# Last batch of a fused decoder layer: logits on TensorE, earlier table rows, powers before gathers, other buffers for the late experts

## The chip, the cores and the metric

The kernel runs on one core of one Trainium2 chip. Its time is the device time of one launch in microseconds (us). Five engines work at once, each in the order of its own queue: PE (matmuls), DVE (vector), ACT (scalar), POOL and SP (which only issues DMAs here). They wait for each other by semaphores.

## What is computed

One decoder layer over x of 8 batches with 256 tokens of 512 channels, all in float32:

```python
x = x + _L0_attn_ref(_layernorm(x), w_qkv, w_out)            # 16 heads, causal
x = x + _L0_xattn_ref(_layernorm(x), mask, ctx, ctx, wq, wk, wv, wo)
x = x + _L0_ffn_ref(_layernorm(x), wg, W, b)

def _L0_ffn_ref(x, wg, W, b):
    logits = xt @ wg                                         # 2048 tokens, 8 experts
    probs = softmax(logits); idx = argmax(probs); gate = probs[idx]
    return gate * (xt @ W[idx].T + b[idx])
```

Every token thus goes through one expert of eight, a 512x512 matrix. In the cross attention the keys are the 256 context rows and the batch's own 256 rows.

## The kernel before

Float32 products are made in three passes: each operand is split into a high part (ACT copies it to fp32r) and a low part (operand minus high part, a DVE or POOL subtraction), and `three_pass` (line 61) multiplies high by high, low by high, high by low.

**Three stages.** Self attention runs first (up to about 342 us). Cross attention (`cross_attention`) follows, batch by batch, and then `Products`, the experts' products over blocks of 128 tokens.

**A batch of the cross attention** is a list of jobs in `ORDER`, each of one PSUM bank: X (transposes of normalized rows), s (scores), q, p (transposes of the probabilities), o (probabilities by values), k, y (output), v. X, q, k and v are made one batch ahead, so the last batch, B-1 = 7, has none of them: its list is `LAST` (s0 s1 p0 p1 o0 to o3 y0 y1 Y0 l0 Y1 l1). PE does the matmuls of the list in order, ACT the high parts and the exponentials, DVE the maxima, low parts and `add_output`. Batch 0 and batch 6 are written out, batches 1 to 5 are a loop (on PE batches 1 to 6).

**Logits.** In batches 0 to 6 DVE computes each logit by a dot product (`dot`, line 1602): the 512 normalized channels of 128 tokens by one column of wg, which a DMA has spread over all partitions into `bias_sb`; 16 dots a batch. `DOTS` and `LAST_DOTS` place them behind jobs. In the last batch PE does it: Y0 and Y1 transpose the normalized rows (line 1457), DVE moves them to SBUF (`move_rows`), l0 and l1 multiply by wg (line 1505), DVE moves the 8 logits a token (`move_logits`).

**Routing.** `choose` picks the expert of each token, `count` (PE) and `place_tokens` (DVE) rank the tokens, `gates` gives the gate, and POOL writes token number and gate into a table in DRAM, sorted by expert (`store_entries`, line 890). Routing of a batch runs in the next batch, for batch 7 in the products. After batch 6, `known_blocks` (DVE) works out the first KNOWN = 7 blocks of 128 entries that are complete.

**Blocks.** There are 23. For each, SP reads the block's place from SBUF and fetches the 128 table rows (`entries`, line 1030), a copy turns token numbers into gather numbers (line 1050, POOL, for the first four; ACT, line 1822, later), POOL gathers the rows x and normalized x of these tokens (line 1042) into one of six places, two in each of the three `stage` buffers, PE transposes them (line 1856) and multiplies by the expert's weights, DVE adds bias, gate and residual (lines 1911, 1915), POOL scatters the result.

**Expert weights.** `ExpertWeights.BUFFER` says where each of the eight experts lands before it is split: (0, 1, 0, 1, 2, 3, 4, 2), with 0 to 2 the `stage` buffers, 3 the first half of `bias_sb`, 4 the two buffers `xin` and `xn`. A buffer is loaded again when its former expert is split, and the gathers of a `stage` buffer wait for its last expert. Low parts are made in the order of the experts, by POOL (0, 1, 2) and DVE (3 to 7) (line 1109), high parts by ACT (line 1097).

## Time and profile before

| | |
|---|---|
| median of 3 runs | 753.01 us (752.57 to 753.04) |
| the profiled execution's own time | 752.73 us |
| its span (first to last instruction) | 751.0 us |
| PE, DVE, ACT, POOL busy | 665.8, 560.9, 307.7, 323.4 us |
| mean granted TensorE clock | 0.954 of full |

Busy times are sums over the whole span; a matmul's duration includes the drain of its pipeline, so that spacings between starts tell more than durations. In views by time, "xN" is a number of instructions merged in one row, with the start of the first; square brackets give the idle time of the engine before them and what ended it.

### The profile page before, as it was taken

The page shows a single profiled execution, that of the slowest core. Times are in us where ns is not written, and L with a number is a line of the kernel's source. Part 1 is how long each engine was busy: PE and PEld are TensorE (multiplying, and loading weights), DVE is VectorE, ACT ScalarE, POOL GpSimd, SP SyncE. Part 2 cuts the span into 40 slices and gives each one's busy share as a digit, 9 for nine tenths or more (in the row PEclk, how much of TensorE's full clock was granted, in tenths as well). Part 3 has the DMA queues.
Part 4 walks back from the last instruction along what each step waited for, and adds up shares of the span by engine and source line. Part 5 has one row for each costly group of instructions (what it writes and reads, how often), then busy time and mean ns, then how long its engine had stood idle before and what let it go on. Part 6 is the DMA issues. An engine that isn't in the chain of part 4 may idle for free.

```text
span 751.0 us, 19013 instructions
## 1 busy us (share of the span) xinstructions
PE 665.8 (89%) x5872; PEld 588.7 (78%) x5873; DVE 560.9 (75%) x1683; ACT 307.7 (41%) x986; POOL 323.4 (43%) x551
## 2 busy tenths in 40 slices
PE   4768999999999989899999999999999927569994
PEld 4657898989898879788989899898989826448883
DVE  4667788888888878764788888887979887555663
ACT  3445655656666666643232323232324323112220
POOL 4377757575757686832302010101013531335652
PEclk9889999999999999999999999999999968579998
DMA  6486875656556556836723342516040771646520
GB/s 251 134 169 121 136 141 112 147 115 150 130 125 146 117 127 123 188 72 232 289 76 127 42 142 25 146 22 155 12 140 0 193 228 33 202 124 208 168 94 14
DMA packets 143050, 97.21 MB, mean 129 GB/s; under 512 B 110750, under 2 KB 114974, under 8 KB 142624
## 3 DMA queue, kind: packets, MB, share of 16 engines
q1 hardware_dynamic: 137344, 84.10, 45.9%
q0 software_dynamic: 5664, 12.61, 5.5%
q8 instruction: 19, 0.31, 0.2%
q14 instruction: 23, 0.19, 0.1%
HBM read 58.24 MB, written 18.77 MB: 103 GB/s over the span
## 4 chain that ended last, share of the span: by engine, by line
PE 34%; DVE 7%; issue 6%; POOL 3%; DMA 2%; ACT 1%; DVEq 0%; SPq 0%; POOLq 0%; ACTq 0%
PE b_bank L61 31%; DVE w_lo L1551 1%; PE b_bank L1856 1%; DMA bias_sb<-in_wo 1%; DVE w_lo L1109 1%; PE b_bank L1457 1%; DVE b_unwanted L1602 1%; POOL w_lo L1109 1%; POOL w_lo L1344 1%; DMA stage<-x2n,k_gather_no 1%; DMA k_tab<-slots 1%; DVE b_smax L1567 1%; PE b_bank L1505 0%; ACT w_hi L1385 0%; ACT w_hi L1395 0%
## 5 line engine op out<-in xcount | busy, mean ns | idle before, releaser
L509 ACT ACTIVATE prob<-prob,shift 128x128 f32<-128x128 f32 (+1 forms) x256 | 114.6, 449 | 116.0 <-POOL shift L420 115.7
L61 PE MATMUL b_bank<-w_hi 128*128 128x256 f32 (+1 forms) x528 | 107.5, 326 | 4.0 <-DVE w_lo L1551 4.0
L61 PE MATMUL a_job<-w_hi 128*128 128x256 f32 (+1 forms) x488 | 95.0, 318 | 15.7 <-DVE w_lo L712 7.3
L1385 ACT CAST w_hi<-b_bank 128x256 fp32r<-128x256 f32 (+1 forms) x128 | 52.9, 450 | 127.1 <-PE b_bank L61 114.9
L61 PE MATMUL b_bank<-w_lo,w_hi 128*128 128x256 f32 (+1 forms) x528 | 104.4, 320 | 0.0
L61 PE MATMUL b_bank<-w_hi,w_lo 128*128 128x256 f32 (+1 forms) x528 | 104.4, 320 | 0.0
L733 DVE CUSTOM_DVE_ANT_0 prob<-a_s,mask 128x128 f32<-128x128 f32 (+1 forms) x256 | 79.7, 348 | 30.4 <-PE a_s L609 30.2
L61 PEld LDWEIGHTS a_job<-w_hi 128*128 128x128 f32 x488 | 71.7, 196 | 25.5 <-DVE w_lo L712 7.9
L61 PEld LDWEIGHTS b_bank<-w_hi 128*128 128x128 f32 x528 | 81.9, 193 | 12.4 <-DVE w_lo L1551 5.9
L741 DVE TENSOR_TENSOR p_part<-prob,p_part 128x384 f16<-128x384 f32 x128 | 78.2, 611 | 13.2 <-POOL p_part L427 11.6
L61 PEld LDWEIGHTS b_bank<-w_lo,w_hi 128*128 128x128 f32 x528 | 82.4, 192 | 7.1
L61 PE MATMUL a_job<-w_lo,w_hi 128*128 128x256 f32 (+1 forms) x488 | 87.9, 303 | 0.0
L61 PEld LDWEIGHTS b_bank<-w_hi,w_lo 128*128 128x128 f32 x528 | 82.4, 193 | 6.9
L61 PE MATMUL a_job<-w_hi,w_lo 128*128 128x256 f32 (+1 forms) x488 | 87.3, 302 | 0.0
L1602 DVE CUSTOM_DVE_ANT_0 b_unwanted<-xn_sb,bias_sb 128x512 bf16<-128x512 f32 x112 | 82.0, 755 | 3.4 <-issue 1.3
L420 POOL TENSOR_SCALAR shift<-nmax 128x2 f32<-128x2 f32 x128 | 44.2, 345 | 84.9 <-DVE nmax L733 80.6
L1551 DVE TENSOR_TENSOR w_lo<-b_bank,w_hi 128x256 fp32r<-128x256 f32 (+1 forms) x128 | 62.7, 511 | 21.4 <-ACT w_hi L1385 21.2
L61 PEld LDWEIGHTS a_job<-w_lo,w_hi 128*128 128x128 f32 x488 | 72.5, 196 | 3.0
L61 PEld LDWEIGHTS a_job<-w_hi,w_lo 128*128 128x128 f32 x488 | 72.4, 195 | 2.8
L427 POOL CAST p_part<-prob 128x384 f16<-128x384 f32 x128 | 64.3, 503 | 12.3 <-DMA pt<-p_part 3.6
L712 DVE TENSOR_TENSOR w_lo<-a_job,w_hi 128x256 fp32r<-128x256 f32 (+1 forms) x92 | 43.2, 477 | 18.5 <-ACT w_hi L496 18.1
L509 ACT ACTIVATION_READ_ACCUMULATOR prob<-prob,shift 128x1 f32 x256 | 48.1, 188 | 0.0
(191 smaller groups left out, 1117.0 us busy)
## 6 DMA issues: line engine op xcount, KB each, us to landing
stage<-in_w SPq DMA_DIRECT2D x6, 1024.0 KB, 11.6
xin<-in_x SPq DMA_DIRECT2D x8, 512.0 KB, 4.0
xr<-in_x SPq DMA_DIRECT2D x8, 512.0 KB, 3.8
x<-xr SPq DMA_DIRECT2D x8, 512.0 KB, 3.2
xin<-x SPq DMA_DIRECT2D x8, 512.0 KB, 9.0
stage<-in_ctx_t SPq DMA_DIRECT2D x8, 512.0 KB, 3.6
stage<-in_ctx SPq DMA_DIRECT2D x8, 512.0 KB, 4.8
xr<-x SPq DMA_DIRECT2D x8, 512.0 KB
```

Of the source, the lines that this page charges most:

```text
L61: ins = pe_matmul(out, a, b, start=first and i == 0, stop=last and i == len(steps) - 1)
L420: nc.gpsimd.tensor_scalar(shift[:, e, :], nmax[:, e, :], LN_UNIT, None, ALU.add).then_inc(shift_done, 1)
L427: nc.gpsimd.tensor_copy(p_part[:, t % NPROB, 0, :], prob[:, t % NPROB, :]).then_inc(p_hi_done, 1)
L509: a = nc.scalar.activation(prob[:, e % NPROB, cols], prob[:, e % NPROB, cols], ACT.Exp, scale=-1.0, bias=shift[:, e, q:q + 1], accum_out=r ...
L712: nc.vector.tensor_tensor(lo, src, hi, ALU.subtract).then_inc(job_ev, 1)
L733: m = nc.vector.tensor_tensor_reduce(out=prob[:, s % NPROB, cols], in0=s_ps[s % HG][:, q, 0:P * (q + 1)], in1=mask[:, P * (1 - q):], scale ...
L741: nc.vector.tensor_tensor(p_part[:, t % NPROB, 1, :], prob[:, t % NPROB, :], p_part[:, t % NPROB, 0, :], ALU.subtract).then_inc(p_done, 1)
L1109: engine.tensor_tensor(lo[:, c, :], part[:, c - chunks.start, :], hi[:, c, :].bitcast(F32), ALU.subtract)\
L1344: nc.gpsimd.tensor_tensor(wt_lo["o"], wo_raw, wt_hi["o"].bitcast(F32), ALU.subtract).then_inc(wo_split, 1)
L1385: nc.scalar.copy(hi, src).then_inc(job_hi, 1)
L1551: nc.vector.tensor_tensor(lo, src, hi.bitcast(F32), ALU.subtract).then_inc(job_ev, 1)
L1602: nc.vector.tensor_tensor_reduce(out=unwanted[:, i % 2, :], in0=xn3_sb[:, t, :], in1=wg_all[:, e, :], scale=1.0, scalar=0.0, op0=ALU.mult, ...
```

## The change

Seven edits:

- Logits of batches 0 to 6 go to PE: Y0, Y1, l0, l1 join `ORDER`, the dots, the spread copy of wg and its load go away. The seven PSUM banks are now used in turn.
- `ctx_t_lo` moves from behind y0 to behind s1 on DVE.
- `BUFFER` becomes (0, 1, 0, 1, 2, 3, 0, 4): expert 5 goes to `bias_sb`, which is free from the start, 6 to `stage` 0, 7 to `xin` and `xn`. Block places take the `stage` buffers in the order 1, 2, 0 (`PLACES`).
- The low part of expert 2 goes from POOL to DVE, between the scores of the last batch; the other low parts shift by some pieces.
- SP asks for the table rows of the first four blocks, then stores batch 7, loads the last half of the bias, and asks for blocks 4 to 6.
- POOL does both powers of the last batch (`rstd_tile`) ahead of the first gather.
- The gather numbers of the first four blocks are copied by ACT.

```diff
-        ORDER = ("X0 X1 s0 s1 q0 q1 p0 p1 q2 q3 o0 o1 o2 o3 k0 y0 y1 k1 k2 k3 v0 v1").split()
+        ORDER = ("X0 X1 s0 s1 q0 q1 p0 p1 q2 q3 o0 o1 o2 o3 k0 y0 y1 k1 k2 k3 v0 Y0 Y1 v1 l0 l1").split()
...
-    BUFFER = (0, 1, 0, 1, 2, 3, 4, 2)
+    BUFFER = (0, 1, 0, 1, 2, 3, 0, 4)
...
+    def first_numbers(self, nc, act):
+        for k in range(self.AHEAD):
+            act.wait_ge(self.tab_in[k], 16)
+            nc.scalar.copy(self.gather_no[:, k, :], self.tab[:, k, 0:1]).then_inc(self.first_no_done, 1)
+
     def first_gather(self, nc, pool, tick, experts, k):
         if k % (self.RX // STAGED) == 0:
-            experts.wait_split(pool, experts.last_in(k // (self.RX // STAGED)))
-        pool.wait_ge(self.tab_in[k], 16)
-        nc.gpsimd.tensor_copy(self.gather_no[:, k, :], self.tab[:, k, 0:1]).then_inc(self.first_no_done, 1)
+            experts.wait_split(pool, experts.last_in(self.PLACES[k // (self.RX // STAGED)]))
...
             sp.wait_ge(wo_split, 2)
-            sp.dma_start(bias_sb[:], bass.AP(tensor=wg_t.tensor, offset=wg_t.offset, ap=[[0, P], [1, E * D]]))\
-                .then_inc(wg_all_in, 16)
+            experts.load(sp, w, 5)
+            load_bias(1)
...
             sp.wait_ge(job_ev, ev_at("X1", B - 2))
-            experts.load(sp, w, 6)
+            experts.load(sp, w, 7)
             batch(B - 2, True, False)
-            experts.load(sp, w, 3)
-            sp.wait_ge(dots_done, (B - 1) * TB * E)
-            experts.load(sp, w, 5)
-            load_bias(1)
-            experts.load(sp, w, 7)
+            for e in (3, 6):
+                experts.load(sp, w, e)
             sp.wait_ge(blocks.known_done, 2)
             sp.wait_ge(routing.entries_in, 16 * TB * (B - 1))
-            for k in range(Blocks.KNOWN):
+            for k in range(Blocks.AHEAD):
                 blocks.entries(sp, routing.table, 0, k)
+            batch(B - 1, False, False)
             experts.wait_split(sp, 5)
             load_bias(0)
-            batch(B - 1, False, False)
+            for k in range(Blocks.AHEAD, Blocks.KNOWN):
+                blocks.entries(sp, routing.table, 0, k)
...
             experts.low(nc.gpsimd, 1)
-            experts.low(nc.gpsimd, 2)
...
             rstd_tile(0)
+            rstd_tile(1)
             blocks.first_gather(nc, pool, tick_pool, experts, 0)
-            rstd_tile(1)
...
             experts.high(nc, act, 7)
+            blocks.first_numbers(nc, act)
             products.act(act)
...
-                dve.wait_ge(dots_done, n * TB * E)
+                dve.wait_ge(job_ev, ev_at("l1", n - 1))
                 dve.sem_inc(tick, 1)
                 routing.choose(nc, dve, n - 1)
+                experts.low(nc.vector, 2, (0, 1))
                 scores_max("s0", n)
+                experts.low(nc.vector, 2, (2, 3))
                 scores_max("s1", n)
...
+                experts.low(nc.vector, 3)
                 lo_part("o0", n)
-                experts.low(nc.vector, 3, (0, 1))
                 lo_part("o1", n)
-                experts.low(nc.vector, 3, (2, 3))
...
-        LOWS = {0: (6, (2, 3)), 2: (7, (0, 1)), 3: (7, (2, 3))}
+        LOWS = {0: (6, (0, 1)), 1: (6, (2, 3)), 2: (7, (0, 1)), 3: (7, (2, 3))}
```

What moves, by the order of the instructions. First PE at the end of a loop's batch, from the end of v0 (`w_hi` and `w_lo` hold weights and operands alike, `b_bank` is a PSUM bank). Before, from v0's last pass on (the last row is the next batch):

```order
L61 MATMUL b_bank<-w_hi,w_lo 128x512 x4
L1442 REGISTER_ALU
L61 MATMUL b_bank<-w_hi 128x512 x4
L61 MATMUL b_bank<-w_lo,w_hi 128x512 x4
L61 MATMUL b_bank<-w_hi,w_lo 128x512 x4
L1516 REGISTER_ALU
L1516 COMPARE_AND_BRANCH
L61 MATMUL b_bank<-w_hi 128x512 x4
```

Now, from Y0 on:

```order
L1435 MATMUL b_bank<-ident,xn_sb 128x128 x4
L1420 REGISTER_ALU
L1435 MATMUL b_bank<-ident,xn_sb 128x128 x4
L1420 REGISTER_ALU
L61 MATMUL b_bank<-w_hi 128x512 x4
L61 MATMUL b_bank<-w_lo,w_hi 128x512 x4
L61 MATMUL b_bank<-w_hi,w_lo 128x512 x4
L1420 REGISTER_ALU
L1482 REGISTER_ALU
L1487 MATMUL b_bank<-b_wg,b_prob 128x8 x4
L1420 REGISTER_ALU
L1487 MATMUL b_bank<-b_wg,b_prob 128x8 x4
```

Between v0 and v1 stand the eight transposes of the normalized rows, and behind v1 the eight matmuls by wg, of eight columns each.

Next DVE at the seam between batch 6 and batch 7, up to the scores' maxima (L1602 is a dot, L832 to L843 is `choose`, L1567 and L1548 are the maxima). Before:

```order
L1602 ISA b_unwanted,r_logits<-xn_sb,bias_sb 128x512
L1602 ISA r_logits 128x1
L832 TENSOR_REDUCE r_lmax<-r_logits 128x2
L834 TENSOR_TENSOR r_diff<-r_logits,r_lmax 128x16
L835 TENSOR_TENSOR r_eq<-r_logits,r_lmax 128x16
L838 TENSOR_TENSOR r_eq<-r_eq,r_rank 128x16
L841 TENSOR_REDUCE r_best<-r_eq 128x2
L843 TENSOR_TENSOR r_onehot<-r_eq,r_best 128x16
L1567 TENSOR_REDUCE b_smax<-b_bank 128x1
L1569 TENSOR_SCALAR b_nmax<-b_smax 128x1
L1567 TENSOR_REDUCE b_smax<-b_bank 128x1
```

Now:

```order
L1569 COPY r_logits<-b_bank 128x8 x2
L832 TENSOR_REDUCE r_lmax<-r_logits 128x2
L834 TENSOR_TENSOR r_diff<-r_logits,r_lmax 128x16
L835 TENSOR_TENSOR r_eq<-r_logits,r_lmax 128x16
L838 TENSOR_TENSOR r_eq<-r_eq,r_rank 128x16
L841 TENSOR_REDUCE r_best<-r_eq 128x2
L843 TENSOR_TENSOR r_onehot<-r_eq,r_best 128x16
L1113 TENSOR_TENSOR w_lo<-stage,w_hi 128x512 x2
L1548 TENSOR_REDUCE b_smax<-b_bank 128x1
L1550 TENSOR_SCALAR b_nmax<-b_smax 128x1
L1113 TENSOR_TENSOR w_lo<-stage,w_hi 128x512 x2
L1548 TENSOR_REDUCE b_smax<-b_bank 128x1
```

The dots are gone, and the four pieces of expert 2's low part stand ahead of the two maxima.

Last SP's queue behind the table rows that it asks for first (L1030 and L1032; `in_bias` is the bias, `x2n` takes the rows of the last batch). Before, the end of the seven rows asked for:

```order
L1027 ISA x2
L1030 ISA
L1030 DMA k_tab<-slots 128x2
L1260 DMA bias_sb<-in_bias 128x2048
L1292 DMA x2n<-x_sb 128x2x512
L1296 DMA x2n<-xn_sb 128x2x512
L1027 TENSOR_LOAD k_at_i
L1027 ISA x2
```

Now, the end of the four:

```order
L1029 ISA x2
L1032 ISA
L1032 DMA k_tab<-slots 128x2
L1270 DMA x2n<-x_sb 128x2x512
L1274 DMA x2n<-xn_sb 128x2x512
L1238 DMA bias_sb<-in_bias 128x2048
L1029 TENSOR_LOAD k_at_i
L1029 ISA x2
L1032 ISA
```

The stores and the bias load now come ahead of the rows of blocks 4 to 6.

## Rows read from the trace of the kernel before

**Rows 1.** The page: the span and PE.

```profile
span 751.0 us, 19013 instructions
...
PE 665.8 (89%) x5872; PEld 588.7 (78%) x5873; DVE 560.9 (75%) x1683; ACT 307.7 (41%) x986; POOL 323.4 (43%) x551
```

**Rows 2.** Windows: busy time (instructions) of PE, PEld, DVE, ACT, POOL; PEclk, DMA.

```profile
488.10:524.30 36.20, 35.88 (x240) 32.71 (x238) 30.42 (x86) 10.76 (x25) 4.11 (x6) 1.00 0.36 90
...
602.60:614.80 12.20, 0.31 (x6) 0.21 (x5) 11.77 (x29) 1.04 (x4) 5.81 (x5) 0.68 0.75 201
618.20:620.90 2.70, 2.68 (x12) 2.70 (x13) 0.89 (x7) 2.70 (x2) 0.89 (x1) 0.50 0.20 85
```

**Rows 3.** Timeline of PE, X0 and X1 of batch 6: start, duration, what.

```profile
560.33 1.03 PE L1457 MATMUL b_bank<-ident,xn 128*128 128x128 f32 x8
561.12 1.17 PE L61 MATMUL b_bank<-w_hi 128*128 128x512 f32 x4
```

**Rows 4.** Timeline of PE, l0 and Y1 of the last batch.

```profile
644.82 1.84 PE L1505 MATMUL b_bank<-b_wg,b_prob 128*128 128x8 f32 x8 [5.94 <-DVE b_prob L1583]
646.52 1.09 PE L1457 MATMUL b_bank<-ident,xn_sb 128*128 128x128 f32 x4
```

**Rows 5.** Timeline of PE, end of q3 and start of o0, batch 5.

```profile
536.60 0.64 PE L61 MATMUL b_bank<-w_hi,w_lo 128*128 128x256 f32 x4
537.56 0.74 PE L61 MATMUL b_bank<-w_hi 128*128 128x256 f32 x4 [0.32 <-DVE w_lo L1551]
```

**Rows 6.** Timeline of the seam: last scores, dots, low pieces, p0, o0, y0.

```profile
594.01 13.58 POOL L1109 TENSOR_TENSOR w_lo<-stage,w_hi 128x512 fp32r<-128x512 f32 x8
...
601.54 1.07 PE L61 MATMUL b_bank<-w_hi,w_lo 128*128 128x512 f32 x4
...
611.12 0.68 DVE L1602 CUSTOM_DVE_ANT_0 b_unwanted<-xn_sb,bias_sb 128x512 bf16<-128x512 f32 x1
...
614.83 1.94 PE L1478 MATMUL b_bank<-ident,b_prob 128*128 128x128 f32 x8 [1.43 <-ACT b_prob L1402]
...
617.29 3.71 ACT L1097 CAST w_hi<-stage 128x2048 fp32r<-128x2048 f32 x2
...
618.22 1.19 PE L61 MATMUL b_bank<-w_hi 128*128 128x256 f32 x4 [1.45 <-DVE w_lo L1551]
...
621.90 0.68 DVE L1109 TENSOR_TENSOR w_lo<-stage,w_hi 128x512 fp32r<-128x512 f32 x1
...
627.91 1.17 PE L61 MATMUL b_bank<-w_hi,c_xt_hi 128*128 128x512 f32 x4 [1.12 <-DVE c_xt_lo L1551]
```

**Rows 7.** Timeline of SP's queue: the table rows asked for.

```profile
636.25 7.44 SPq L1030 DMA_DIRECT2D k_tab<-slots  x7
...
667.40 11.45 SPq L1030 DMA_DIRECT2D k_tab<-slots  x9
```

**Rows 8.** The page: loads of an expert, KB each, us to landing.

```profile
stage<-in_w SPq DMA_DIRECT2D x6, 1024.0 KB, 11.6
```

**Rows 9.** Timeline of the tail: powers, first product, fifth gather, its rows.

```profile
643.58 0.54 DVE L1655 TENSOR_SCALAR xn_sb<-x_sb,b_mv,b_rstd 128x512 f32<-128x512 f32 x1 [5.33 <-POOL b_rstd L1368]
...
654.86 2.07 PE L61 MATMUL b_bank<-w_hi,c_xt_hi 128*128 x4 [1.77 <-DVE c_xt_lo L1921]
...
668.06 1.37 POOL L1042 DMA_INDIRECT stage<-x2n,k_gather_no  x1 [10.64 <-DVE w_lo L1109]
...
672.87 1.11 PE L1856 MATMUL b_bank<-ident,stage 128*128 128x128 f32 x4 [6.69 <-DMA stage<-x2n,k_gather_no]
674.60 1.64 PE L61 MATMUL b_bank<-w_hi,c_xt_hi 128*128 x3 [0.62 <-issue]
```

**Rows 10.** Chain of waits: the first table row, then blocks in the loop.

```profile
636.25 4.24 DMA k_tab<-slots
...
679.53 0.44 PE b_bank L1856 x4
682.78 0.44 PE b_bank L1856 x4
```

More of the change, by code:

```diff
@@ L910 @@
     KNOWN = -(-((B - 1) * S - E * (P - 1)) // P)
+    PLACES = (1, 2, 0)
     REST = COUNT + LOOK - KNOWN
@@ L1116, in last_in, with cross_attention @@
         return max(e for e in range(E) if self.BUFFER[e] == b)
-def cross_attention(nc, ident, routing, blocks, products, x1, x1_out, x1_last_out, ctx, ctx_t, wo, wg, wg_t,
+def cross_attention(nc, ident, routing, blocks, products, x1, x1_out, x1_last_out, ctx, ctx_t, wo, wg,
                     x2n, x2n_out, xin, xr, xn, x2_sb, xn3_sb, bias, bias_sb, bias_in, stage, w, experts):
@@ L1429, in wait_bank @@
             def wait_bank(j, n):
-                same = [i for i in order(n)[:order(n).index(j)] if number(i, n) == number(j, n)]
-                if same:
-                    last, of = same[-1], n
+                before = order(n).index(j) - RING
+                if before >= 0:
+                    last, of = order(n)[before], n
                 elif isinstance(n, int) and n < 1:
@@ L1437, in wait_bank @@
                     of = n - 1
-                    last = [i for i in order(of) if number(i, of) == number(j, n)][-1]
+                    there = len(order(of))
+                    last = order(of)[max(i for i in range(there) if i % RING == before + RING)]
                 if last[0] == "s":
@@ L1614, in batch @@
                         routing.gates(nc, dve, n - 1)
-                    if j == "k1":
-                        wait(dve, xn3_out, 16 * n)
-                        dve.wait_ge(ln3_rstd, n + 1)
-                        norm_apply(1, xn3_sb, x2_sb, xn3_ready)
-                    own, before = dots_behind(j, n)
-                    for i in own:
-                        dot(i, n)
-                    for i in before:
-                        dot(i, n - 1)
                     if j == "k0" and has_routing(n):
                         routing.place_tokens(nc, dve, n - 1)
-                    if j == "y0":
+                    if j == "s1":
                         ctx_t_lo(n + 1)
@@ L1679, in last_batch @@
                 tile_stats(0, n)
-                experts.low(nc.vector, 4, (2, 3))
                 add_output("y1", n)
@@ L1694, in last_batch @@
                 routing.choose(nc, dve, n)
-                experts.low(nc.vector, 6, (0, 1))
+                experts.low(nc.vector, 5, (2, 3))
                 routing.gates(nc, dve, n)
@@ L1932, in dve, with program @@
         finish(0, BLOCKS - 1)
-def program(nc, x, ctx, ctx_t, w_qkv, w_out, wq, wk, wv, wo, wg, wg_t, w, bias, out):
+def program(nc, x, ctx, ctx_t, w_qkv, w_out, wq, wk, wv, wo, wg, w, bias, out):
     with ExitStack() as cx:
@@ L1956, in program @@
         products = Products(nc, cx, ident, routing, blocks, experts, x2n_out, bias_sb, bias_in, out)
-        cross_attention(nc, ident, routing, blocks, products, x1, x1_out, x1_last_out, ctx, ctx_t, wo, wg, wg_t,
+        cross_attention(nc, ident, routing, blocks, products, x1, x1_out, x1_last_out, ctx, ctx_t, wo, wg,
                         x2n, x2n_out, xin, xr, xn, x2_sb, xn3_sb, bias, bias_sb, bias_in, stage, w, experts)
```

59 lines of the change are left out of this document (18 added, 41 removed).

## The prediction

> **What bounds the kernel now.** I read the page first: over the span of 751.0 us PE is busy 89% [rows 1]. Such a share is a mean over stages, so the windows come next. In a middle batch of the cross attention PE is busy 35.88 of 36.20 us at full clock [rows 2]: there PE sets the time, and whatever is added to PE is paid in full. The second row there is the opposite, the seam before the last batch: 12.2 us with 0.31 us of PE. The chain of waits and the timeline tell what happens at the seam and behind it, so I split the kernel into seven equal PE-bound batches (X0 of batch 0 starts at about 343, of batch 6 at 560.33) and a tail after 602.6, in which PE mostly waits.
>
> **What the seven batches pay.** The change takes 16 dot products a batch off DVE and puts Y0, Y1, l0, l1 on PE. Y0 and Y1 are together eight transposes, as X0 and X1 are, and these take 561.12 - 560.33 = 0.79 us at full clock [rows 3]. l0 and l1 are 16 recorded matmuls, two for each of the eight; the only ones in the trace ran at half clock, eight in 1.84 us, 0.23 us each [rows 4]. Their cost at full clock isn't shown, so I bound it. From above: 0.23 each, 3.7 us a batch. From below: 0.099 us each, which is what one transpose with the same 128x128 weight load takes [rows 3], 1.6 us a batch. A matmul with eight columns can hardly be anything but its weight load, and the transposes halve with the clock (four took 1.09 us at the half clock [rows 4], eight 1.03 at the full one [rows 3], both with the last one's drain). I take 1.6. Together 2.4 us a batch, 16.7 us for batches 0 to 6 (the last batch had these jobs already); at 0.23 it would be 31.4.
>
> The Trainium skill (TensorE: Matmul & The Clock Gate, LDWEIGHTS) prices a weight load by its columns over 1.2, without a factor for the clock: 107 ns for 128. By it the logits would cost 1.7 instead of 1.6 us a batch, 0.9 us in all; the sum here doesn't use it.
>
> Something comes back. In each middle batch PE waits once, before o0, for the low part of p1: four matmuls take 0.48 us of it at a time, the last four before o0 began at 536.60, so o0 could begin at 537.08 and began at 537.56 [rows 5], 0.48 us late. DVE is late there because dots stand between the score maxima and the low parts. Without them, and with the low part of ctx_t in place of some of them, DVE should reach that low part about 0.7 us earlier, so the wait goes: 0.45 us in six batches, 2.7 us. Cover for the new jobs: Y0 needs xn3, which DVE has ready about 2 us before PE gets there (k1, k2, k3 and v0 lie between); l0 needs Y1 moved, which v1's 2.7 us cover with some 0.5 us to spare; the next s0 needs v1 evacuated, covered by l0, l1, X0 and X1. If those margins fail, PE waits in every batch. Batches: **+14.0 us**; s1 of the last batch ends at about 616.4 instead of 602.6.
>
> **The seam.** Before, DVE runs the last dots until 611.7, stretched to 1.7 us each while POOL makes low parts of experts 1 and 2 (eight in 13.58 us, 1.70 each [rows 6]); a dot beside no POOL work takes 0.68 [rows 6]. Only then come the first maximum, the exponentials, p0 at 614.83 and o0 at 618.22 [rows 6]: 15.6 us from PE's last score matmul (602.6) to o0. Now the logits of batch 6 are there when s0 starts. DVE chooses and does half of expert 2 while PE runs s0, the maximum of s0, the other half (two pieces each time, 0.68 us a piece at most [rows 6]), the maximum of s1; p0 can follow s1 at once, p1 waits for the second exponential, and o0 comes about 4.0 us after s1. **-11.6 us**; o0 at about 620.5, later than before by 2.3. The gap is short, so I let the clock stay at its high level; before, the p and o jobs ran at the low one (0.50 granted in the third row of [rows 2]).
>
> **From o0 to y0.** Before 627.91 - 618.22 = 9.7 us [rows 6]. At full clock the four o jobs take 5.8 us, and DVE's last low part 0.6 more. But expert 3 gets in the way: its load starts when POOL has done expert 1, about 5 us before s1 ends, so at 611.4; loads of 1 MB take about 10 to 11.6 us to land (11.6 in the middle of six [rows 8]), 621.4 to 623. ACT casts experts 3 and 4 (3.71 us [rows 6]) ahead of o0's high part, and DVE does all four pieces of expert 3 ahead of o0's low part. So y0 starts 8 us after o0, between 6.5 and 10. **-1.7 us** (from -3.2 to +0.3).
>
> **From y0 to the first product.** Before 654.86 - 627.91 = 26.95 us [rows 6, 9]. In it DVE waited 5.33 us for the second power [rows 9]: POOL had it queued behind the first gather, which waited for its table row, asked for at 636.25 [rows 7] behind the load of expert 7, and landed 4.24 us later [rows 10]. Now both powers are ahead of the gathers. Next in line is DVE itself: moves, known blocks, and four low pieces before its last choice; then table rows, whose gathers are due 2 us before PE wants them. ACT's copies of numbers replace POOL's 0.2 us casts and cost nothing: the rows land after ACT's last expert, and POOL would have waited anyway. **-5.4 us** (from -7.2, if l0 and l1 run at full clock, to -3).
>
> **From the first product to the loop.** Before, product 3 starts at 674.60, 19.7 us after product 0 [rows 9]. PE waited 6.69 us for gather 4, which POOL held back 10.64 us until DVE had done expert 7, since experts 4 and 7 shared its buffer [rows 9]. Now gathers 4 and 5 want the buffer of experts 0, 2, 6, and expert 6 is done one product earlier, some 3 us after product 0 starts: its rows land at +7.6, PE wants them at +11.3. So the wait goes with its 0.6 us of issue, and the clock doesn't fall behind it: that first product took 679.53 - 674.60 = 4.9 us against 2.8, with 3.24 us a block afterwards [rows 9, 10]. **-9.4 us**. Next late are the rows that need the last batch's entries, asked for at 667.40 [rows 7], 12.5 us after product 0. Row 7 lands at +16.8, its gather at +22, and PE wants it at about +21.5: **+0.7 us** (0 to 4). The 16 remaining blocks are PE-bound and stay.
>
> **Sum.** 14.0 - 11.6 - 1.7 - 5.4 - 9.4 + 0.7 = -13.4 us against the profiled execution's own 752.73 us: 739.3 us. The median of the runs is 753.01, so the execution stands 0.3 below it, which I leave aside. A measurement of this kernel can tell about 0.2% (1.5 us) from no change.
>
> **Rivals.**
> - *Loads and rows bind the tail* (chance 0.2). Expert 3 lands late, DVE's pieces are passed on to o3, y0 starts 10 us or more after o0 (+2), and block 7's row is late by the whole 4 us (+3). For: a load's landing in this trace is 11.6 us in the middle [rows 8], and SP's entries for blocks 4 to 6 now come behind the bias load. Against: gathers have slack where I count. 739.3 + 5 = 744.3.
> - *The clock stays high through the tail* (0.1). From y0 to the first product PE works with shorter pauses than before, and the half-clock logits and products shrink: 1.8 us at l0 and l1, 2 us at product 0. For: the idle stretches become short. Against: PE still has under half its time filled there. 735.5.
> - *PE's logits don't get cheaper with the clock* (0.07). One mechanism: the 16 small matmuls of each batch cost 0.23 us each at full clock too. Then 7 x 2.1 = 14.7 us more, and 754.0, slower than before. It decides the sign once a batch's four new jobs cost more than 2.4 + 13.4 / 7 = 4.3 us. For: this is the only price the trace has for them. Against: transposes with the same weight load cost 0.099.
> - *The dots had cover and DVE is late anyway* (0.05): l0 waits for Y1's move by 0.7 us in each of seven batches. 744.
>
> **How the numbers follow.** My forecast has 0.58. Its own bounds (o0 to y0 1.5 each way, y0 to product 2, block 7 up to 3) give 736 to 743.5; taking in most of the first, second and fourth rival makes it 734.5 to 745.5, and leaves out the slower one and the far ends. Faster by over 0.2% needs under 751.5: all but the third rival and a stacking of mishaps, 0.92. Within 0.2% 0.03, slower 0.05.
>
> **What would show it.** Right: a middle batch of 38.1 us (X0 to X0) with PE idle under 0.1 at o0; 16 logits matmuls about 0.1 us apart; no 12 us hole but one of 2 us before p1; y0 at about 628.5, the first product at 650, product 3 at 662.5; no wait of POOL for DVE before gather 4. Wrong: a batch of 39 or more, PE waiting for Y1's move, ACT waiting for the load of expert 3 by more than 3 us, or PE waiting for a gather between blocks 4 and 9.

## The result, and the profile after

The changed kernel takes 748.04 us (median of 5 runs, 745.21 to 750.7) against 752.99 (751.65 to 753.04) for the kernel before on the same chip: ratio 0.9939, 95% interval 0.9923 to 0.9954. That is faster by 5 us, where 13.7 below the median of 753.01 were forecast; the time lies above the upper end of the range, 745.5. The profiled execution took 748.04 us with a span of 746.3.

The page of the profile after, span and busy time. Against [rows 1] PE has 14.7 us more and DVE 64 less:

```profile
span 746.3 us, 19018 instructions
...
PE 680.5 (91%) x6040; PEld 604.6 (81%) x6041; DVE 496.8 (67%) x1491; ACT 310.0 (42%) x990; POOL 313.2 (42%) x543
```

Its windows (columns as in [rows 2]): the logits of batch 0, then batch 1 from X0 to X0. PE has no pause in a batch:

```profile
381.70:383.50 1.80, 1.80 (x18) 1.76 (x17) 0.76 (x2) 0.59 (x1) 0.00 (x0) 1.00 0.00 0
383.45:421.71 38.26, 38.26 (x263) 35.27 (x263) 22.37 (x58) 11.15 (x25) 3.56 (x4) 1.00 0.35 76
```

Its timeline of PE: the logits of batch 0, the end of s1 with the ranks behind it, p0, p1, o0, y0, Y0, l0, Y1, product 0, product 2, the transposes of block 4, and a product in the loop. A bracket gives the idle time and what ended it:

```profile
381.74 1.85 PE L1487 MATMUL b_bank<-b_wg,b_prob 128*128 128x8 f32 x16
383.45 1.07 PE L1435 MATMUL b_bank<-ident,xn 128*128 128x128 f32 x8
...
617.68 1.07 PE L61 MATMUL b_bank<-w_hi,w_lo 128*128 128x512 f32 x4
618.59 0.18 PE L861 MATMUL r_ranks<-r_onehot,r_before 128*128 128x8 bf16 x1
...
618.73 0.64 PE L1456 MATMUL b_bank<-ident,b_prob 128*128 128x128 f32 x4
620.74 0.63 PE L1456 MATMUL b_bank<-ident,b_prob 128*128 128x128 f32 x4 [1.38 <-ACT b_prob L1378]
622.82 1.19 PE L61 MATMUL b_bank<-w_hi 128*128 128x256 f32 x4 [1.45 <-DVE w_lo L1532]
...
631.18 1.16 PE L61 MATMUL b_bank<-w_hi,c_xt_hi 128*128 128x512 f32 x4 [1.11 <-DVE c_xt_lo L1532]
...
642.04 1.84 PE L1487 MATMUL b_bank<-b_wg,b_prob 128*128 128x8 f32 x8 [1.16 <-DVE b_prob L1564]
643.74 1.09 PE L1435 MATMUL b_bank<-ident,xn_sb 128*128 128x128 f32 x4
...
652.27 2.07 PE L61 MATMUL b_bank<-w_hi,c_xt_hi 128*128 x4 [1.77 <-DVE c_xt_lo L1881]
...
661.74 1.19 PE L61 MATMUL b_bank<-w_hi,c_xt_hi 128*128 x4 [0.85 <-DVE c_xt_lo L1881]
...
666.83 0.66 PE L1816 MATMUL b_bank<-ident,stage 128*128 128x128 f32 x4 [2.03 <-DMA stage<-x2n,k_gather_no]
...
683.22 1.68 PE L61 MATMUL b_bank<-w_hi,c_xt_hi 128*128 x4 [2.14 <-DVE c_xt_lo L1881]
```

The hole of 12 us at the seam [rows 2, 6] has become two waits of 1.4 us, and p0 follows s1 at once. What is left is at the other end: block 4's rows, and a wait at 683 that was not there.

The chain of waits shows where block 4's rows came from: gather 4 was issued at 656.72 and took 10.07 us.

```profile
651.54 3.98 DMA k_tab<-slots
...
655.63 0.20 ACT k_gather_no L1782
...
656.72 10.07 DMA stage<-x2n,k_gather_no
```

The kernel cut at the same places, from the timelines of PE (product 3 is the one behind block 4's transposes):

| | end of s1 | s1 to o0 | o0 to y0 | y0 to product 0 | to product 3 | to the end of the span |
|---|---|---|---|---|---|---|
| before | 602.6 | 15.6 | 9.7 | 26.95 | 19.7 | 76.4 |
| forecast | 616.4 | 4.1 | 8.0 | 21.5 | 12.0 | 75.4 |
| after | 618.6 | 4.2 | 8.4 | 21.1 | 15.6 | 78.4 |

The forecast's -9.4 stands in two columns: -7.7 up to product 3, -1.7 for the clock behind it. The middle columns came close to the forecast. The misses are 2.2 us in the batches, 3.6 between product 0 and product 3, and 3.0 behind product 3: together 8.8, the whole of the 8.7 us between 739.3 and 748.04.

### The profile page after: what moved, and what is told of

It reads as the page before. It is cut to its first block, busy times and chain, and to the rows that moved or that the text cites. A ratio compares the mean times of both kernels' runs of the same rounds, so it can differ in the third digit from the quotient of the medians.

```text
span 746.3 us, 19018 instructions
## 1 busy us (share of the span) xinstructions
PE 680.5 (91%) x6040; PEld 604.6 (81%) x6041; DVE 496.8 (67%) x1491; ACT 310.0 (42%) x990; POOL 313.2 (42%) x543
## 3 DMA queue, kind: packets, MB, share of 16 engines
q0 software_dynamic: 5664, 12.61, 5.9%
## 4 chain that ended last, share of the span: by engine, by line
PE 48%; DMA 2%; DVE 2%; issue 1%; ACT 1%; POOL 0%; SPq 0%; DVEq 0%; POOLq 0%; ACTq 0%
PE b_bank L61 42%; PE b_bank L1487 2%; PE b_bank L1435 2%; DMA stage<-x2n,k_gather_no 1%; PE b_bank L1816 1%; PE b_bank L1459 1%; DMA k_tab<-slots 1%; DVE w_lo L1113 0%; DVE w_lo L1532 0%; ACT w_hi L1101 0%; DVE b_prob L1564 0%; POOL result L1753 0%; ACT w_hi L1361 0%; POOL b_rstd L1344 0%; ACT b_prob L1378 0%
## 5 line engine op out<-in xcount | busy, mean ns | idle before, releaser
L1361 ACT CAST w_hi<-b_bank 128x256 fp32r<-128x256 f32 (+1 forms) x128 | 55.0, 447 | 153.3 <-PE b_bank L61 132.7
L741 DVE TENSOR_TENSOR p_part<-prob,p_part 128x384 f16<-128x384 f32 x128 | 78.3, 611 | 14.4 <-POOL p_part L427 12.7
L420 POOL TENSOR_SCALAR shift<-nmax 128x2 f32<-128x2 f32 x128 | 44.2, 345 | 84.1 <-DVE nmax L733 79.7
L712 DVE TENSOR_TENSOR w_lo<-a_job,w_hi 128x256 fp32r<-128x256 f32 (+1 forms) x92 | 43.3, 478 | 18.7 <-ACT w_hi L496 18.2
L496 ACT CAST w_hi<-a_job 128x256 fp32r<-128x256 f32 (+1 forms) x92 | 36.8, 409 | 17.4 <-PE a_job L61 16.0
```

The costliest lines, as they stand in the source:

```text
L420: nc.gpsimd.tensor_scalar(shift[:, e, :], nmax[:, e, :], LN_UNIT, None, ALU.add).then_inc(shift_done, 1)
L496: nc.scalar.copy(hi, src).then_inc(job_hi, 1)
L712: nc.vector.tensor_tensor(lo, src, hi, ALU.subtract).then_inc(job_ev, 1)
L741: nc.vector.tensor_tensor(p_part[:, t % NPROB, 1, :], prob[:, t % NPROB, :], p_part[:, t % NPROB, 0, :], ALU.subtract).then_inc(p_done, 1)
L1361: nc.scalar.copy(hi, src).then_inc(job_hi, 1)
```

## The experiments

Theory: the 8-byte writes of the last batch's table entries (L890, issued at 652.28 and 653.82, ahead of gather 4) delay gather 4 and all behind it; the rest of the miss is in batch 0 and in the price of a logit. Rivals: the bias load, issued beside them, takes the bandwidth; and, for what did work, that early rows and early powers each gain by themselves.

### All logits by PE, and nothing else

The kernel before with the new `ORDER`, without `dot`. With it come the banks in turn and the low part of ctx_t behind s1, and the loads of expert 5 and of the bias no longer wait for dots; the order of the last batch, the table rows, powers and gathers stay. Of the edit, the new order:

```diff
-        ORDER = ("X0 X1 s0 s1 q0 q1 p0 p1 q2 q3 o0 o1 o2 o3 k0 y0 y1 k1 k2 k3 v0 v1").split()
+        ORDER = ("X0 X1 s0 s1 q0 q1 p0 p1 q2 q3 o0 o1 o2 o3 k0 y0 y1 k1 k2 k3 v0 Y0 Y1 v1 l0 l1").split()
```

> The kernel before with one part of the change: all logits by PE in every batch, the dot products of DVE gone. The order of the last batch, of the table rows, of the powers and of the gathers stays that of before. Theory: the seven batches pay 16 us (s1 of the last batch ends at about 618.6, as in the changed kernel), the seam gives 11.5 back (o0 some 4.1 us behind s1), and everything from o0 on lasts as before, so 757.5 us, 4.5 above before; the rest of the change is then worth 9.5. Rival: the stages behind o0 were also short of data that now comes 4.6 us earlier against them (expert 3, the bias, the table rows), and this part alone gives 753 or less; the powers and the early rows are then worth 5 or less.

Measured 758.9 us (757.03 to 762.18), ratio 1.0076 (1.0053 to 1.0099): slower. By its trace s1 ends at 619.3; o0 starts 4.2 us behind that, y0 9.3 behind o0, product 0 29.1 behind y0, product 3 19.5 behind product 0. The theory held for the batches and the seam. It was 1.4 us too low, mostly since from y0 to product 0 it takes 29.1 us and not the 26.95 of before: l0 waits 6.86 us instead of 5.94. Timeline of PE, y0, l0 and block 4's transposes:

```profile
632.84 2.04 PE L61 MATMUL b_bank<-w_hi,c_xt_hi 128*128 128x512 f32 x4 [3.33 <-DVE c_xt_lo L1532]
...
651.91 1.84 PE L1487 MATMUL b_bank<-b_wg,b_prob 128*128 128x8 f32 x8 [6.86 <-DVE b_prob L1564]
...
679.95 1.11 PE L1816 MATMUL b_bank<-ident,stage 128*128 128x128 f32 x4 [6.50 <-DMA stage<-x2n,k_gather_no]
```

Both waits of [rows 4, 9] are there. So the headline part of the change loses by itself, 16.7 us paid for 11.4, and the other parts are worth some 10 us on top of it.

### Both powers ahead of the first gather, and nothing else

```diff
-            blocks.first_gather(nc, pool, tick_pool, experts, 0)
             rstd_tile(1)
+            blocks.first_gather(nc, pool, tick_pool, experts, 0)
```

> The kernel before with one part of the change: the power of the second tile ahead of the first gather. Theory (the prediction's step): xn3 of the second tile and with it Y1, l1 and the last batch's choice stand behind this power, which starts 5.3 us after its operand; product 0 starts about 21.6 us behind y0 instead of 26.95, the rest follows: 747.5 to 749 us, 4 to 5.5 below before. Rival: product 0 comes earlier, but gather 4 stays where it is (its place waits for expert 7's low part and for the table rows), PE waits there as much longer, and the time is within 1.5 us of before.

Measured 752.19 (750.42 to 754.21), ratio 0.9999 (0.9989 to 1.0009): the rival was right in the sum, but product 0 didn't come earlier either: it starts 27.3 us behind y0 (26.95 before). Timeline of PE, l0 and Y1, then the transposes of blocks 0, 1 and 4, and product 0:

```profile
640.96 1.85 PE L1505 MATMUL b_bank<-b_wg,b_prob 128*128 128x8 f32 x8 [0.83 <-DVE b_prob L1583]
642.65 1.09 PE L1457 MATMUL b_bank<-ident,xn_sb 128*128 128x128 f32 x4
...
647.93 1.11 PE L1856 MATMUL b_bank<-ident,stage 128*128 128x128 f32 x4 [1.46 <-DMA stage<-x2n,k_gather_no]
...
655.37 1.11 PE L1856 MATMUL b_bank<-ident,stage 128*128 128x128 f32 x4 [6.22 <-DMA stage<-x2n,k_gather_no]
656.45 2.07 PE L61 MATMUL b_bank<-w_hi,c_xt_hi 128*128 x4
...
674.32 1.11 PE L1856 MATMUL b_bank<-ident,stage 128*128 128x128 f32 x4 [6.73 <-DMA stage<-x2n,k_gather_no]
```

l0's wait of 5.94 us [rows 4] is gone, and block 1's rows take its place: gather 1, issued at 646.00, landed at 655.3, behind the bias load that SP had sent off at 645.70; that this load is what held it, no run shows. Removing the second power's wait gives nothing as long as the rows behind it are late.

### The second power back behind the first gather

```diff
-            rstd_tile(1)
             blocks.first_gather(nc, pool, tick_pool, experts, 0)
+            rstd_tile(1)
```

> The changed kernel with the second power behind the first gather again. In its trace the second power ends at 640.07 and the first gather is issued at 640.24, since the table rows now come 5 us sooner. Theory: early rows alone already take the 5.3 us wait away, the order of the power and the gather is worth no more than the 1.2 us that a gather's issue takes: the time is 0 to 1.2 us above the changed kernel's. Rival: the gather waits for ACT's copy, the power waits with it, and the time is 3 us or more above.

Measured 748.77 (746.72 to 754.92), ratio 0.9962 (0.9942 to 0.9983), against 0.9939 for the changed kernel: 1.7 us above by the ratios, with intervals that overlap. The trace has y0 to product 0 at 22.9 us instead of 21.1, and block 4's transposes wait 0.88 instead of 2.03. So the order of power and gather is worth some 1.8 us at product 0, a little more than expected, and part of it is given back at gather 4. Even with the old order of power and gather the stretch is 4 us shorter than before, which leaves the early rows as the larger part; alone they were not tried.

### Without the scatter of the last batch's entries, and with half of it

```diff
-        sp.wait_ge(routing.entries_in, 16 * NT)
+        sp.wait_ge(routing.entries_in, 16 * TB * (B - 1))
...
-        routing.store_entries(nc, pool, tick_pool, B - 1)
```

> The changed kernel without the scatter of the last batch's table entries (the eighth batch's rows of the expert stage are left out of the output; all blocks are still gathered, multiplied and stored). Theory: gather 4 takes 10 us to land because the 8-byte writes of this scatter go through the same queue just ahead of it; without them it lands within 4.5 to 5 us of its issue, product 3 starts 12 instead of 15.6 us behind product 0, and the tail is 3.5 to 6 us shorter: 742 to 744.5. Rival: gather 4 is slow for the load of the bias's second half, which runs beside it; then it still takes 8 us or more, product 3 stays 15 behind product 0, and the time is within 1 us of the changed kernel's.

Measured 741.49 (741.07 to 743.7), ratio 0.9854 (0.9835 to 0.9873), a little below the 742 to 744.5 of the theory. Product 3 starts 12.7 us behind product 0. The second run leaves out one of the two scatters, 128 entries of 256.

> The changed kernel with half of the scatter of the last batch's entries (the first 128 tokens' entries; the other 128 tokens of the last batch get no expert output, everything else is computed). Theory (the 8-byte writes hold the queue, so the delay goes with their number): gather 4, 4.5 us without them and 10.1 with both, lands after 6.5 to 8 us; the time is between those two runs, 743 to 746. Rival (the first write is what delays, or the queue's switch from writes to reads): gather 4 takes 9 us or more with half of them as well, and the time is within 1 us of the changed kernel's.

Measured 741.36 (738.87 to 742.85), ratio 0.9835 (0.9817 to 0.9853). Windows over the time of gather 4, of the changed kernel:

```profile
656.00:658.00 2.00, 2.00 (x12) 1.63 (x11) 1.79 (x8) 0.33 (x1) 1.04 (x1) 0.90 0.00 0
658.00:660.00 2.00, 2.00 (x10) 1.64 (x9) 1.02 (x3) 0.44 (x3) 0.73 (x1) 1.00 0.98 55
660.00:662.00 2.00, 1.15 (x7) 0.77 (x7) 1.97 (x5) 0.77 (x3) 0.52 (x2) 1.00 0.94 82
662.00:664.00 2.00, 2.00 (x10) 1.61 (x10) 1.96 (x4) 0.00 (x0) 1.70 (x2) 1.00 1.06 55
...
666.00:668.00 2.00, 0.80 (x5) 0.57 (x5) 1.14 (x2) 0.48 (x1) 0.08 (x1) 1.00 1.02 408
```

and of the run without the scatter:

```profile
658.00:660.00 2.00, 2.00 (x12) 1.64 (x11) 1.02 (x3) 0.77 (x3) 0.15 (x1) 1.00 0.79 203
```

The last two columns are to be read together. In the first fence the DMA engines are busy for 6 us and move 55 to 82 GB/s; at 666, when the writes have landed, gathers of the same kind move 408. In the second the gather moves 203 GB/s from the start. The bias load is in both runs, and from 656 to 658 the engines had nothing to do (0.00): that rival is out. The 4 KB packets of the gathers take 1.2, 0.7 and 1.3 us in the three windows of the changed kernel and 0.16 from 666 on. Gather 4 lands 10.1 us after its issue with both scatters, 6.6 with one (656.13 to 662.7), 4.0 with none (656.68 to 660.7). These are one profile each, and three more of the changed kernel, shown below, have 7.9, 6.1 and 7.3. What holds in all of them is the distance from the issue of the first scatter to the landing of gather 4: 14.5, 14.0, 13.1 and 13.3 us with both, 10.9 with one. The landing goes with the number of writes, as the theory said.

The time doesn't: half the scatter costs nothing that these runs can tell. There gather 4 is in at 662.7 and PE wants it at 664.25, behind product 2. The delay has a due time, and only what exceeds it is paid. I had expected 743 to 746 since I scaled the time and not the landing.

Both runs change more than the delay of gather 4. SP has no missing entries to wait for and asks for block 7's row at 658.71 without the scatter and at 660.04 with half of it, instead of 664.72; and the rows of the tokens left out are neither gathered nor stored (POOL's queue moves 11.04 and 11.82 MB instead of 12.61). Up to product 3, which needs nothing of the last batch, they show what the writes cost: from product 0 to product 3 it is 12.7 and 12.8 us instead of 15.6 (14.3 to 15.0 in three more profiles of the changed kernel). The 3 us or more that they save behind product 3 they don't divide between the three.

The Trainium skill (DMA: Bandwidth & Descriptors, Specifications) says that below 512 B an SDMA engine does a read-modify-write. These writes are of 8 B, and by the trace 256 of them take from 655.6 to 664.0 to land, so the trace agrees in direction; that it is the read-modify-write that costs, no run here tells.

### The scatter behind gather 4, and gather 4 earlier

First the two only swapped:

```diff
-        routing.store_entries(nc, pool, tick_pool, B - 1)
...
+            if isinstance(i, int) and k == AHEAD:
+                routing.store_entries(nc, pool, tick_pool, B - 1)
```

> The changed kernel with the scatter of the last batch's entries issued behind gather 4 instead of ahead of it. Theory: gather 4 lands within 5 us, product 3 starts 12 behind product 0, but the entries are in the table 2 to 5 us later, so the rows that wait for them are asked for later, and PE has a new hole of 1 to 4 us at blocks 7 to 9; sum within 2 us of the changed kernel. Rival (the queue isn't the cause): gather 4 still takes 8 us or more, the later entries come on top, and the time is 2 to 5 us above the changed kernel's.

Measured 754.29 (752.51 to 756.44), ratio 1.0014 (1.0 to 1.0028), where a time within 2 us of the changed kernel's was expected. Gather 4 landed by 662.3, 5.1 us after its issue, and product 3 came 12.7 us behind product 0: the theory of the queue held. Its price was wrong: gather 5, now the first one behind the writes, is slow in its place. Chain of waits, then timeline of PE:

```profile
661.13 11.11 DMA stage<-x2n,k_gather_no
```

```profile
672.36 1.11 PE L1817 MATMUL b_bank<-ident,stage 128*128 128x128 f32 x4 [3.76 <-DMA stage<-x2n,k_gather_no]
...
687.91 2.07 PE L61 MATMUL b_bank<-w_hi,c_xt_hi 128*128 x4 [2.24 <-DVE c_xt_lo L1882]
```

Then gather 4 ahead of the scatter without holding that back as much, by doing expert 6's low part sooner:

```diff
-    AHEAD, LOOK = 4, 3
+    AHEAD, LOOK = 5, 3
...
-                experts.low(nc.vector, 5, (2, 3))
+                experts.low(nc.vector, 6, (0, 1))
                 routing.gates(nc, dve, n)
...
-        LOWS = {0: (6, (0, 1)), 1: (6, (2, 3)), 2: (7, (0, 1)), 3: (7, (2, 3))}
+        LOWS = {0: (6, (2, 3)), 2: (7, (0, 1)), 3: (7, (2, 3))}
```

> The changed kernel, with gather 4 and its table row and number ahead of the scatter of the last batch's entries: expert 6's low part moves forward into DVE's short waits between y0 and product 0, expert 5's before it, its last half behind block 0's low part. The run that only swapped scatter and gather 4 issued gather 4 at 657.2 and the scatter at 658.5, and block 4 waited 3.8 us, block 7 and the tail some 5 more. Theory: gather 4 is issued at 653 to 654.5, the scatter right behind it at 654.5 to 656, 2 to 3 us later than in the changed kernel; gather 5 is the slow one, but is wanted 3.3 us later, so PE's wait at blocks 4 and 5 falls from 2.0 to under 1, and the entries are late by 2 us: 745 to 748.5. Rival: the entries are what the tail hangs on (rows of block 7 on), each us that the scatter is later is paid in full, and the time is 749 to 752.

Measured 749.58 (746.22 to 751.99), ratio 0.9951 (0.993 to 0.9972): the rival's range, though the interval overlaps that of the changed kernel. Gather 4 was issued at 653.97, the scatters at 655.26 and 656.58, and PE's wait moved to block 5 (1.42 us at 668.89). SP asks for block 7's row at 667.38 instead of 664.72: what is late now is everything that needs the entries. Moving the writes only chooses who waits; fewer or earlier writes would be needed, which I didn't try.

### Batch 0

The low part of ctx_t of batch 0 alone put back behind y0.

```diff
-                    if j == "s1":
+                    if j == ("y0" if isinstance(n, int) and n == 0 else "s1"):
                         ctx_t_lo(n + 1)
```

> The changed kernel, with the context's low part of batch 0 alone put back behind y0. In the changed kernel it stands at 353.1, takes 2.89 us beside a low part on POOL (1.22 elsewhere), and PE waits 1.10 us behind it. Theory (DVE and POOL are in each other's way): the PE wait at 358 goes, batch 0 is 1.1 us shorter, the time 1 us below the changed kernel's, which a profile shows better than the times. Rival: batch 0 stays as long, the split only waits in another place.

Measured 746.24 (745.93 to 746.78), ratio 0.992 (0.9907 to 0.9933). Timeline of the changed kernel, DVE, POOL and PE:

```profile
353.03 1.90 POOL L1319 CAST w_hi<-bias_sb 128x2048 fp32r<-128x2048 f32 x1 [8.48 <-DMA bias_sb<-in_wo]
...
353.12 2.89 DVE L1541 TENSOR_TENSOR w_lo<-stage,w_hi 128x1024 fp32r<-128x1024 f32 x1 [1.78 <-ACT w_hi L1371]
355.01 5.44 POOL L1321 TENSOR_TENSOR w_lo<-bias_sb,w_hi 128x2048 fp32r<-128x2048 f32 x1
...
358.01 0.71 PE L61 MATMUL b_bank<-w_hi 128*128 128x256 f32 x4 [1.10 <-DVE w_lo L1532]
```

and of this run, POOL and DVE:

```profile
354.79 4.62 POOL L1321 TENSOR_TENSOR w_lo<-bias_sb,w_hi 128x2048 fp32r<-128x2048 f32 x1
...
357.24 2.19 DVE L1513 TENSOR_SCALAR b_veps<-b_mv 128x2 f32<-128x2 f32 x1
```

The low part takes 1.23 us in the batches after, 2.89 here: POOL's cast began 0.09 us before it and ended at 354.93, and the low part ended 1.08 us behind that. Without it there, batch 0 (X0 to X0) lasts 38.82 us, against 39.58 to 40.05 in four profiles of the changed kernel and 36.13 before. So about 1 us of the batches' miss is this. The rival has a part too: POOL's 4.62 us still stand there and now hold a tiny operation for 2.19 us, until both end together at 359.4, and PE waits 0.53 us at 364.49, as it did before the change (0.44 at 364.02).

### Dots on DVE where they are hidden, logits on PE where they aren't

The first sum of the prediction says that PE pays 2 us a batch for a gain that only the last seam has. So: the changed kernel with batches 0 to 5 as before (the low part of ctx_t behind y0 too), and batch 6 in the new order, here called `SIX`.

```diff
-            return ORDER if not isinstance(n, int) or n < B - 1 else LAST
+            return ORDER if not isinstance(n, int) or n < B - 2 else SIX if n == B - 2 else LAST
...
+            sp.wait_ge(dots_done, (B - 2) * TB * E)
+            experts.load(sp, w, 5)
+            load_bias(1)
             for e in (4, 2):
```

> The changed kernel, but batches 0 to 5 compute their logits on DVE as before and only batches 6 and 7 on PE; expert 5 and half of the bias are loaded once the dot products of batch 5 are through. Theory: PE pays 2.4 us once instead of seven times and gets the o0 wait of 0.45 in six batches back: 14.0 of the 16.1 us go away, batch 0's 1.5 us for the collided split too, less the 0.45 waits: s1 of the last batch ends at 605 to 606, the seam and the tail are those of the changed kernel, 734.5 to 736.5 us. Rival: the loads of expert 3, 4 and 5 and of the table rows bind the last batch when it starts 13 us sooner (they are paced by DMA and by batch 5, not by PE), a wait for a load shows on ACT or DVE between o0 and product 0, and the time stays above 740.

Measured 744.97 (744.22 to 745.15), ratio 0.9889 (0.9873 to 0.9906). s1 ended at 606.6, as expected, but o0 came 11.9 us behind it instead of 4.2: the rival took 7.7 us. Timeline of ACT, then of DVE:

```profile
608.98 1.90 ACT L1101 CAST w_hi<-stage 128x2048 fp32r<-128x2048 f32 x1 [8.86 <-DMA stage<-in_w]
```

```profile
610.91 1.29 DVE L1113 TENSOR_TENSOR w_lo<-stage,w_hi 128x512 fp32r<-128x512 f32 x2 [8.28 <-ACT w_hi L1101]
612.12 0.68 DVE L1572 TENSOR_REDUCE b_smax<-b_bank 128x1 f32<-128x512 f32 x1
```

Expert 2 came late behind expert 5 and the bias, and the first maximum stood behind its low part. Next, experts 2 and 4 ahead of 5, and the bias behind 3:

```diff
+            for e in (2, 4):
+                experts.load(sp, w, e)
             sp.wait_ge(dots_done, (B - 2) * TB * E)
             experts.load(sp, w, 5)
-            load_bias(1)
-            for e in (4, 2):
-                experts.load(sp, w, e)
...
+            experts.load(sp, w, 3)
+            load_bias(1)
+            experts.load(sp, w, 6)
```

> The run with DVE's dot products in batches 0 to 5, its loads in another order: experts 2 and 4 first, then 5, 7 and 3, half of the bias behind them. In the first such run s1 ended at 606.6 as expected, but the cast of expert 2 waited for its load until 608.98 and the maxima of the last batch stood behind its low part on DVE, so o0 came 11.9 us behind s1 instead of 4.1. Theory (loads bound it): the cast of expert 2 no longer waits, o0 comes 4 to 5 us behind s1, at 611, and the time is 736 to 739. Rival: expert 3 or 5 becomes the late one instead (they need 12 to 15 us of load behind batch 5's dot products), ACT waits over 3 us for it, and the time stays above 741.

Measured 739.82 (738.25 to 743.34), ratio 0.9843 (0.9819 to 0.9867), with the next run the fastest complete kernel here: 12.5 us below before, and by the ratios some 7 below the changed one. o0 comes 4.2 us behind s1, but ACT waits 4.78 us for expert 3, so y0 comes 11.1 behind o0: theory at the first place, rival at the second. Last, the bias behind expert 6 as well:

```diff
-            experts.load(sp, w, 3)
+            for e in (3, 6):
+                experts.load(sp, w, e)
             load_bias(1)
-            experts.load(sp, w, 6)
```

> The second run with DVE's dot products in batches 0 to 5, with half of the bias loaded behind experts 3 and 6. There ACT waited 4.78 us for expert 3's load (issued at 599.45, in at 613.7 behind the bias, whose rows are read 128 times) and o3's low part stood behind it: y0 came 11.0 us behind o0 instead of 8.4. Theory: expert 3 lands by 610, the wait at y0 falls from 2.48 to 1.1 us, 737 to 739. Rival: expert 3 is late for the 4.5 MB ahead of it, not for the bias, and the time stays at 739.5 to 741.

Measured 740.6 (739.57 to 742.27), ratio 0.983 (0.9815 to 0.9845): no difference that the intervals show, and ACT waits 5.46 us. It isn't the bias that delays expert 3. Windows of this run over its load (issued at 600.09):

```profile
592.00:596.00 4.00, 4.00 (x25) 3.46 (x24) 1.67 (x4) 2.63 (x3) 2.97 (x4) 1.00 0.99 368
600.00:604.00 4.00, 4.00 (x23) 3.44 (x23) 3.06 (x12) 1.78 (x2) 0.06 (x1) 1.00 0.67 69
...
612.00:616.00 4.00, 4.00 (x36) 4.00 (x35) 0.00 (x0) 0.90 (x1) 2.01 (x2) 1.00 1.06 401
```

POOL had sent off the entries of an earlier batch at 592.21 and 593.58, and they landed from 597 to 606. In that time the transfers of SP's queue fall from 368 to 69 GB/s. No run leaves these writes out, but the runs without the last scatter and with half of it show the same for another transfer of SP's: block 6's table row, asked for at 654.16, 653.74 and 654.20, landed at 661.25 behind both scatters, 659.50 behind one and 656.03 with none. So the small writes hold back transfers of other queues as well, and it needs no common queue to make gather 4 late.

This kernel with the early gather 4 on top:

> The run before with the edit of gather 4 and expert 6's low part on top. Theory: as much as that edit gives to the changed kernel, 0 to 3 us off, 734.5 to 738. Rival: the entries are late, 739 to 742.

Measured 743.22 (741.67 to 744.48), ratio 0.9856 (0.984 to 0.9872): slower by more than the rival had. By its trace, against the run before, 2.9 us are lost between s1 and product 0 (ACT waits 7.3 us for expert 3), 3.6 gained up to product 3, and 5.1 lost behind it, where the entries are late.

### The changed kernel three times more

> The changed kernel as it is, once more. Its times spread over 5.5 us (745.2 to 750.7; before over 1.4), and its profiled run had a wait of PE for DVE at 683.2 with half clock behind it, 3.8 us in all, that the runs without the scatter or with half of it have not. Theory (the wait is set off by the late entries and the late gather 4, but its place and size change from run to run): it stands in another place or is missing here, gather 4 again lands 9 to 11 us after its issue, and the times of these profiles go with the size of the waits behind block 3. Rival (it is fixed by the program): same place, same size, the spread is elsewhere.

> As the run before it: gather 4 lands 9 to 11 us after its issue in every run, and what stands behind block 3 varies; or, by the rival, nothing of it varies.

> As the two runs before it: gather 4 lands 9 to 11 us after its issue, and the waits behind block 3 stand in other places or are missing; by the rival, at 683 again and 2 us long.

Measured 744.22, 744.95 and 746.11 us, beside 753.57 for the kernel before. Gather 4 landed 7.9, 6.1 and 7.3 us after its issue, less than the 9 to 11 expected, and PE waited 1.53, 0.63 and 0.91 us for it; product 3 came 15.0, 14.4 and 14.3 us behind product 0. So the profile first shown has the longest of four. Behind block 4 the waits of over 1.4 us are none; one at 680; and two, at 687.6 and 705.5. So they are not fixed in place. Timeline of DVE of the third run, and of ACT:

```profile
685.03 0.69 DVE L1871 TENSOR_TENSOR xr<-b_bank,bias_sb 128x512 f32<-128x512 f32 x1 [3.44 <-remote]
...
702.97 0.69 DVE L1871 TENSOR_TENSOR xr<-b_bank,bias_sb 128x512 f32<-128x512 f32 x1 [3.42 <-remote]
```

```profile
684.91 0.59 ACT L1792 CAST c_xt_hi<-b_bank 128x512 fp32r<-128x512 f32 x1 [3.86 <-remote]
```

ACT and DVE go on 0.12 us apart, at a moment for which the trace has no releaser ("remote"); both were waiting for PE's results, recorded 3 us before. The runs without the scatter and with half of it have none of these waits. Neither have the kernel before and the run with nothing but the logits moved, where SP asks for block 7's row 12.5 and 13.2 us behind product 0, as late as in the changed kernel (12.45): late entries alone don't make them. From block 4's transposes to PE's last instruction they take 74.9 and 74.8 us, the changed kernel 79.4, 76.9, 79.7 and 80.0.

## Why the prediction was right and wrong

- **What the seven batches pay**: +14.0 forecast, +16.0 measured. The mechanism was right, the o0 wait went, PE has no pause. Two sizes were off. A logit matmul takes 1.71 / 16 = 0.107 us at full clock, not 0.099: 7 x 16 x 0.008 = 0.9 us. And I let the low part of ctx_t move ahead of the low parts of batch 0 without asking what stands beside it on POOL: 1.1 us at 358. In this profile 0.5 us more stand ahead of the batches, whose X0 began at 343.76 instead of 343.24 (343.20 to 344.40 in the other three). At half the clock l0 took (643.74 - 642.04) / 8 = 0.21 us a matmul, so the rival "logits don't get cheaper with the clock" is out; so is "DVE is late anyway", as PE has no pause. The Trainium skill (TensorE: Matmul & The Clock Gate, LDWEIGHTS) puts a weight load at its columns over 1.2 ns, 107 ns for 128. The trace agrees at the full clock; at half of it the measured 0.21 us decides.
- **The seam**: -11.6 forecast, -11.4 measured. DVE's dots were what made the hole, as the run with nothing but the logits moved shows.
- **From o0 to y0**: -1.7 forecast, -1.3 measured. I had PE at full clock through the o jobs; in the first profile they began at half (128x256 jobs of 1.19 us, as in [rows 6]); in the other three of the changed kernel they ran at full, and the stretch was 7.1 us instead of 8.4. And I had expert 3's load in the way, for which ACT waited 0.16 us. Two errors against each other: that the term came so near is luck.
- **From y0 to the first product**: -5.4 forecast, -5.9 measured. What I credited to the powers belongs to powers and rows together: alone, the powers gave nothing, and behind early rows their order is worth 1.8 us.
- **From the first product to the loop**: here is the step that failed. "Its rows land at +7.6, PE wants them at +11.3": the due time was nearly right (with half the scatter PE wants them at +12.4; product 0 is longer at half clock, and product 2 waits 0.56 us for DVE), the issue came at +4.45 instead of about +3 (its table row had landed only at 655.5, asked for behind the bias), and the landing was at +14.5. I took 4.5 us for a gather from the trace of before, where gather 4 was held until 668.06 and the writes of the scatter, issued at 654.86 and 656.42, had landed at 666.7. The change moves the gather into their shadow, and I didn't ask what was in flight ahead of it. The late issue alone would have done no harm: +4.45 and 4.5 us make +9, ahead of +12.4. This stretch is 3.6 of the 8.7 us; without the scatter 0.7 of them is left (12.7 instead of 12.0), so the writes are 2.9 here, and 1.6 to 2.3 in the other three profiles.
- **Block 7's row, +0.7**: measured +2.0 against before behind product 3 where -1.0 was forecast (-1.7 for the clock, +0.7). SP asked for the entries 12.45 us after product 0, as forecast (12.5). Row 7 came late (ACT had it at 670.45, +18.2), but block 7's transposes at 677.25 didn't wait for it: PE lost its time at 683.22, 2.14 us and a product at half clock behind them, some 3.9 in all. These irregular waits were no term of the sum. The runs without and with half of the scatter are free of them, but so is the kernel before; what sets them off, no run shows.
- **Rivals.** "Loads and rows bind the tail" (744.3) is nearest, though by another mechanism: expert 3's load was on time, ACT waited 0.16 us for it. It became true only once the batches were shorter. "The clock stays high through the tail" is out: the last batch's logits and product 0 ran at half clock (1.84 and 2.07 us).

What stays open: why 8-byte writes take some 33 ns each and hold other queues, and what releases ACT and DVE late behind block 4.

## What to carry to other kernels

A transfer that is moved earlier meets other transfers: look up what is in flight at the new time, and take its duration from a row that has the same company, not from where it stood before. Split a gain by where it is bound: work that pays for itself at one seam should be moved at that seam only, which here, with the loads in another order, is worth more than the whole change. And waits in a row on one path may pay only together: the logits alone lost, the powers alone gave nothing.

## What was not expected of the hardware

Small scattered writes slow down other transfers: 256 writes of 8 B land over 8.4 us (655.6 to 664.0), 128 of them over 4.2 (655.1 to 659.3), and over 7.8 us in the kernel before, where hardly anything else is moved from 660 on. While they do, gathers move 55 to 82 GB/s instead of 203 to 408, and loads of another queue 69 instead of 368.

An operation of DVE beside one of POOL can take much more than its own time: 2.89 us for 1.23, and 2.19 for the smallest one (0.17 us by the median of the changed kernel). In both cases the two traces look as if DVE stood still until POOL's instruction was through.

The same program differs from run to run: the changed kernel by 5.5 us in five runs (745.2 to 750.7). The kernel before stays within 1.4 in the five beside them, but spans 4.0 in seventeen others (750.74 to 754.7), so that its transfers collide less is not shown by this.
